# Masks ahead of the values' store, experts sooner, values moved in whole rows

### What is the reference?

```python
x = x + einsum('bct,bcd->bdt', x, W0[cond])              # layer 0
x = x + x @ W.T + lora(x, adapter_idx)                   # layer 1
# layer 2: q, k, v from x; q and k normed and rotated
k_blocks = k_blocks.at[blk, :, off, :].set(k)            # the new tokens go into
v_blocks = v_blocks.at[blk, :, off, :].set(v)            # the paged cache
k_all, v_all = k_blocks[block_tables], v_blocks[block_tables]
allowed = (kpos <= pos) & (kpos > pos - 128)             # window of 128 keys
p = softmax(where(allowed, q @ k_all * SCALE, -inf))
x = x + (p @ v_all) @ Wo.T
x = x + einsum('bsi,bio->bso', x, W3[id]) + b3[id]       # layer 3
```

### Which lines change?

All 32 masks are issued ahead of the first store of values: six before SyncE waits for the writer blocks, 26 after the writer blocks' store. The first unit's values go out and back in two parts, of four and of seven sequences. The other two units go out as whole rows, keys and values together, into `kv_rows`, and the values alone are read back. Experts 0 to 7 are issued in one run, ahead of the second unit's way back, and experts 8 to 15 ahead of the third's. GpSimd's third patch waits for the first patch in place of the first unit's store. TensorE waits for the parts that a pair needs.

```diff
--- before.py
+++ after.py
@@ -38,6 +38,7 @@
 PU = tuple(s * WB for s in SEQS)
 UCOL = (0, PU[0], PU[0] + PU[1])
 FLAT = B * WB
+VALUES = ((0, 0, 4), (0, 4, 7), (1, 11, 11), (2, 22, 10))
 UNIT_OF = [b // SEQS[0] for b in range(B)]
 NW = 3
 NWI = B * NW
@@ -114,7 +115,8 @@
     with ctx:
         wr_rows = nc.dram_tensor("wr_rows", [ROWS, 2 * KV], F32).ap()
         wr_blocks = wr_rows.rearrange("(p o) c -> p (o c)", o=BLOCK)
-        v_rows = nc.dram_tensor("v_rows", [NU, P, BLOCK, KV], F32).ap()
+        v_rows = nc.dram_tensor("v_rows", [P, BLOCK, KV], F32).ap()
+        kv_rows = nc.dram_tensor("kv_rows", [NU - 1, P, BLOCK * 2 * KV], F32).ap()
         mask_rows = nc.dram_tensor("mask_rows", [P, KEYS + LAST], BF16).ap()
 
         cst = sb("cst", [P, cols.width])
@@ -288,7 +290,7 @@
             "span_squared", "span_mask_ready", "span_mask_written", "shifts_ready"))
         s_mask = [sem(f"masks_loaded{i}") for i in range(B // MB)]
         s_vz = sem("v_tails_zeroed")
-        s_vo, s_v = [sem(f"values_out{u}") for u in range(NU)], [sem(f"values_back{u}") for u in range(NU)]
+        s_vo, s_v = [sem(f"values_out{i}") for i in range(len(VALUES))], [sem(f"values_back{i}") for i in range(len(VALUES))]
         s_kt, s_ktk = sem("k_turned"), sem("k_turned_kept")
         s_qtr, s_qt = sem("q_turned"), sem("q_turned_kept")
         s_sc, s_mx, s_exp, s_ri, s_pn = (sem(n) for n in ("scores_ready", "max_ready", "exp_ready", "inverse_ready", "probs_ready"))
@@ -369,11 +371,13 @@
                 x = sp.value_load(shift_i[0:1, b:b + 1], min_val=0, max_val=LAST)
                 sp.dma_start(mask[:, b, :], mask_rows[:, bass.ds(x, KEYS)]).then_inc(s_mask[b // MB], 16)
 
+            for b in range(6):
+                load_mask(b)
 
             for kv in range(2):
                 sp.wait_ge(s_perm[NU, kv], 1)
             sp.dma_start(wr_blocks, blkw[0:NWI, :]).then_inc(s_base, 16)
-            for b in range(2 * MB):
+            for b in range(6, B):
                 load_mask(b)
             sp.wait_ge(s_ids, 16)
 
@@ -383,7 +387,9 @@
 
                         u = b // 8
                         sp.wait_ge(s_kt, 4 * (u + 1))
-                        sp.wait_ge(s_vo[u], 16)
+                        for i, part in enumerate(VALUES):
+                            if part[0] == u:
+                                sp.wait_ge(s_vo[i], 16)
                 else:
                     sp.wait_ge(s_l3, (b - NE) // B4 + 1)
                 e = sp.value_load(ids_i[0:1, b:b + 1], min_val=0, max_val=EXPERTS - 1)
@@ -391,42 +397,45 @@
                     .then_inc(s_we[b % NE // B4], 16)
 
 
-            def values_out(u):
+            def values_out(i):
+                u, b0, n = VALUES[i]
                 sp.wait_ge(s_patch[u], 16)
-                sp.dma_start(v_rows[u, 0:PU[u]], by_o[u][0:PU[u], :, 1, :]).then_inc(s_vo[u], 16)
-
-            def values_back(u):
-                sp.wait_ge(s_vo[u], 16)
                 if u == 0:
+                    slots = slice(WB * b0, WB * (b0 + n))
+                    sp.dma_start(v_rows[slots], by_o[u][slots, :, 1, :]).then_inc(s_vo[i], 16)
+                else:
+                    sp.dma_start(kv_rows[u - 1], blkp[u][:, :]).then_inc(s_vo[i], 16)
+
+            def values_back(i):
+                u, b0, n = VALUES[i]
+                sp.wait_ge(s_vo[i], 16)
+                if i == 0:
                     sp.wait_ge(s_vz, 2)
-                    for i in ((0, 0), (0, 1)):
-                        sp.wait_ge(s_perm[i], 1)
-                b0, b1 = SEQS[0] * u, SEQS[0] * u + SEQS[u]
-                src = v_rows[u, 0:PU[u]].rearrange("(b j) o c -> (j o) b c", j=WB)
-                for i in range(2):
-                    b = b0 + (b0 + i) % 2
-                    main, tail, lo = (KB, 0, KB) if i else (0, P, 0)
-                    sp.dma_start(Vm[:, b:b1:2, :], src[main:main + P, b - b0::2, :]).then_inc(s_v[u], 16)
-                    sp.dma_start(Vt[lo:lo + KB, b // 2:(b1 - 1 - i) // 2 + 1, i, :], src[tail:tail + KB, b - b0::2, :]).then_inc(s_v[u], 16)
+                    for kv in range(2):
+                        sp.wait_ge(s_perm[0, kv], 1)
+                b1, slots = b0 + n, slice(WB * (b0 - SEQS[0] * u), WB * (b0 - SEQS[0] * u + n))
+                if u == 0:
+                    src = v_rows[slots].rearrange("(b j) o c -> (j o) b c", j=WB)
+                else:
+                    src = kv_rows[u - 1][slots, :].rearrange("(b j) (o k c) -> (j o) b k c", j=WB, o=BLOCK, k=2)[:, :, 1, :]
+                for h in range(2):
+                    b = b0 + (b0 + h) % 2
+                    main, tail, lo = (KB, 0, KB) if h else (0, P, 0)
+                    sp.dma_start(Vm[:, b:b1:2, :], src[main:main + P, b - b0::2, :]).then_inc(s_v[i], 16)
+                    sp.dma_start(Vt[lo:lo + KB, b // 2:(b1 - 1 - h) // 2 + 1, h, :], src[tail:tail + KB, b - b0::2, :]).then_inc(s_v[i], 16)
 
             values_out(0)
-            for b in range(2 * MB, 2 * MB + 4):
-                load_mask(b)
+            values_out(1)
             values_back(0)
-            for b in range(4):
+            values_back(1)
+            values_out(2)
+            for b in range(8):
                 expert(b)
-            values_out(1)
-            for b in range(2 * MB + 4, 3 * MB):
-                load_mask(b)
-            values_back(1)
-            for b in range(4, 8):
-                expert(b)
-            values_out(2)
-            for b in range(3 * MB, B):
-                load_mask(b)
             values_back(2)
+            values_out(3)
             for b in range(8, NE):
                 expert(b)
+            values_back(3)
             nxt = NE
             for g in range(NT):
                 while nxt < B and (nxt - NE) // B4 <= g - 1:
@@ -527,7 +536,7 @@
             patch(0)
             patch(1)
 
-            pool.wait_ge(s_vo[0], 16)
+            pool.wait_ge(s_patch[0], 16)
             patch(2)
             pool.wait_ge(s_eidi, 1)
             pool.wait_ge(s_l1, 4)
@@ -1111,8 +1120,9 @@
                     pe.wait_ge(s_ktk, 7)
                 if p % 2 == 0 and p:
                     pe.wait_ge(s_ot, p // 2)
-                pe.wait_ge(s_v[UNIT_OF[2 * p]], 64)
-                pe.wait_ge(s_v[UNIT_OF[2 * p + 1]], 64)
+                for i, (_, b0, n) in enumerate(VALUES):
+                    if b0 <= 2 * p < b0 + n or b0 <= 2 * p + 1 < b0 + n:
+                        pe.wait_ge(s_v[i], 64)
                 for j in range(2):
                     b = 2 * p + j
                     for tail in range(2):
```

### What does the profiler show before the change?

How to read it: one execution, slowest core, us unless ns; L and a number is a source line. 1 busy time by engine, 2 the same in 40 slices (tenths; PEclk the granted TensorE clock), 3 DMA queues, 4 the chain that set the end, 5 groups by cost and what they waited for, 6 DMA issues and landing times.

```text
span 160.6 us, 4138 instructions
## 1 busy us (share of the span) xinstructions
PE 119.0 (74%) x1418; PEld 92.3 (57%) x1418; DVE 97.1 (60%) x318; ACT 80.1 (50%) x233; POOL 63.4 (39%) x65
## 2 busy tenths in 40 slices
PE   7669999989989486683599820497006999999762
PEld 7558858888465176462478520295005777867641
DVE  0599868477998822599519900740018769899361
ACT  3124295665233639977159720436004567888300
POOL 6677605704784500053605610262004756454000
PEclk9956999999999999789569995569755599999999
DMA  3985999989983374649875588733987888862100
GB/s 102 223 268 156 348 422 365 292 314 402 389 268 124 92 241 141 174 107 293 249 243 146 158 234 224 215 75 86 270 267 218 242 248 266 271 183 97 37 33 33
DMA packets 34333, 34.19 MB, mean 213 GB/s; under 512 B 9482, under 2 KB 32398, under 8 KB 33055
## 3 DMA queue, kind: packets, MB, share of 16 engines
q1 hardware_dynamic: 31369, 20.57, 45.7%
q0 software_dynamic: 2528, 12.82, 21.7%
q10 hardware_dynamic: 416, 0.56, 1.1%
HBM read 31.39 MB, written 6.64 MB: 237 GB/s over the span
## 4 chain that ended last, share of the span: by engine, by line
SPq 25%; PE 25%; DMA 17%; issue 13%; DVE 9%; POOL 4%; ACT 3%; another core or an unknown queue 2%; POOLq 1%; DVEq 0%
DMA v_rows<-blkp 7%; SPq L370 6%; SPq L369 5%; DMA blkp<-wr_rows,patch_i 4%; SPq L410 4%; POOL wr_rows L514 3%; SPq L389 3%; PE bank L1137 3%; SPq L390 3%; PE bank L1148 3%; PE bank L996 3%; DMA lens_i<-in_itok_B 3%; SPq L409 2%; PE bank L1003 2%; PE bank L1163 2%
## 5 line engine op out<-in xcount | busy, mean ns | idle before, releaser
L537 POOL TENSOR_TENSOR xin_m<-xin_m,ri 128x704 f32<-128x704 f32 x15 | 22.0, 1465 | 45.7 <-DVE ri L945 45.6
L689 ACT ACTIVATE xin_m<-kvn_m,nb 128x176 f32<-128x176 f32 x64 | 27.5, 438 | 18.2 <-DVE nb L932 18.2
L1083 PE MATMUL bank<-kt_m,natQ 32*64 32x176 f32 x256 | 15.6, 365 | 22.3 <-DVE nb L932 20.6
L975 DVE TENSOR_TENSOR blkp<-blkp,cst 128x512 f32<-128x512 f32 x16 | 14.9, 971 | 27.1 <-DMA blkp<-in_L_cond_W 27.1
L1083 PEld LDWEIGHTS bank<-kt_m,natQ 32*64 32x64 f32 x256 | 9.6, 153 | 26.5 <-issue 25.6
L932 DVE CUSTOM_DVE_ANT_0 kvn_m<-bank,mask_m 128x176 f32<-128x176 f32 x64 | 18.0, 336 | 7.7 <-PE bank L1083 6.3
L699 ACT COPY x_m<-bank 128x512 f32<-128x512 f32 x16 | 9.4, 585 | 15.0 <-PE bank L1095 12.5
L514 POOL DMA_INDIRECT wr_rows<-kvn_m,row_i x8 | 10.6, 1321 | 8.0 <-DVEq L888 5.9
L689 ACT ACTIVATION_READ_ACCUMULATOR xin_m<-kvn_m,nb 128x1 f32 x64 | 12.4, 194 | 0.0
L1095 PE MATMUL bank<-cst,xin_m 128*128 128x128 f32 x64 | 11.4, 307 | 0.7 <-POOL xin_m L537 0.7
L1137 PE MATMUL bank<-w_m,WoT 128*128 128x128 f32 x64 | 11.0, 324 | 1.0 <-DVE w_m L964 0.9
(11 more groups left out here) (194 smaller groups left out, 267.2 us busy)
## 6 DMA issues: line engine op xcount, KB each, us to landing
blkp<-in_L_cond_W SPq DMA_DIRECT2D x32, 256.0 KB, 3.6
v_rows<-blkp SPq DMA_DIRECT2D x2, 968.0 KB
wr_rows<-blkp SPq DMA_DIRECT2D x1, 1536.0 KB, 8.2
mask_m<-mask_rows SPq DMA_DIRECT2D x32, 44.0 KB
vm_m<-v_rows SPq DMA_DIRECT2D x4, 320.0 KB, 3.9
xin_m<-in_x SPq DMA_DIRECT2D x2, 512.0 KB
out<-wq_m SPq DMA_DIRECT2D x8, 128.0 KB, 2.5
v_rows<-blkp SPq DMA_DIRECT2D x1, 880.0 KB
```

The lines of the kernel that those rows point to most:

```text
L537: pool.tensor_tensor(e_, e_, ri[:, p % 2, :].unsqueeze(2).broadcast_to([P, 4, KEYS]), ALU.mult).then_inc(s_pn, 1)
L689: act.activation(pr_seq(n % 2, u, j), S[:, n % 2, u, j, :], ACT.Exp, bias=nb[:, n % 2, 2 * u + j:2 * u + j + 1], scale=-1.0, accum_out=rs[ ...
L975: tt(w_, w_, ident.unsqueeze(1).broadcast_to([P, B4, P]), ALU.add).then_inc(s_wx, 1)
L1083: i_ = mm(bank[2 + (2 * p + u) % 3][GS * T * k:GS * T * k + GS * T, j * KEYS:(j + 1) * KEYS], QT[h, b // B4, b % B4, :], KT[h, b, :], star ...
```

### What were the times without the change?

| what | value |
|---|---|
| median of 3 runs | 160.92 us (160.25 to 162.71) |
| the profiled execution: its own time | 162.41 us |
| the profiled execution: its span in the trace | 160.6 us |
| TensorE busy, share of the span | 119.0 us, 74% |
| VectorE busy | 97.1 us, 60% |
| ScalarE busy | 80.1 us, 50% |
| GpSimd busy | 63.4 us, 39% |
| moved by DMA | 34.19 MB, mean 213 GB/s |
| chain that ended last, share of SyncE's issues | 25% |

### What did the forecast say?

The prediction took the kernel, where the change acts, to be bounded by the third layer's expert weights arriving late. With 1.5 us lost, 8.8 and 11 gained, about 18.5 us, it forecast 142.5 us, range 137 to 149 us.

### Did it help?

Run time went down by 8.7%.

The changed kernel takes 146.36 us (median of 3 runs, 145.96 to 147.77) against 160.92 us (160.25 to 162.71): ratio 0.9135, 95% interval 0.8988 to 0.9283. Ratios and intervals leave out executions that took over 1.5% more than the fastest of the same kernel. The profiled execution of after took 146.36 us with a span of 144.6 us. That of before, at 162.41 us and a span of 160.6 us, was 1.5 us above its median, so spans differ by 16.0 us and medians by 14.6 us.

What follows compares the result with a forecast made beforehand.

Steps and rivals of the forecast that it cites:

- Both halves: SyncE's queue ahead of the expert weights: all masks leave this stretch, and experts 0 to 7 go out back to back.
- sit out the second unit's store: SyncE before the change: waits 10.46 us for this store ahead of experts 4 to 7, then issues eight masks, 10.33 us.
- The second wait: VectorE ahead of its second addition of the identity into four experts: the wait of 8.8 us disappears.
- The first wait: VectorE's first addition: experts 0 to 3 land near 85 us, the addition starting about 1.5 us later than at 83.58.
- experts 0 to 7 then go out back to back from about 74: SyncE's issues: these experts leave from about 74 us, behind a 2 MB whole-row store taken as 10 us.
- The third addition: VectorE's wait for experts 8 to 11: they land near 101 us; of 13.22 us some 2 remain, 11 gained.
- The work behind it: Everything behind VectorE's third addition: stays as it was.
- The sum: Whole kernel: 1.5 us lost, 8.8 and 11 gained, about 18.5 us in all.
- The other side: Rival: doubled bytes make each store twice 10.46 us, third addition stays at 120, about 163 us; no chance of its own.

### Why was the prediction right, and where a step missed?

The main cause of the outcome is that the weights of experts 8 to 11 are in by 105.3 us in place of 120.0 us. VectorE adds the identity into four experts at a time, in order with its work for the pairs, and the third of these additions waits for experts 8 to 11. The kernel ends 39.3 to 40.8 us after that addition starts, in the kernel before, the changed one and five variants that shift it between 103.4 and 116.7 us. The forecast, 142.5 us by a third addition near 101 us, named this wait; 146.36 us lies in its range of 137 to 149 us.

**Both halves are needed.** The sequences are held as three units, and each unit's values are stored to DRAM and read back through the queue in which SyncE issues masks and experts as well. The forecast said that masks out of the stretch and experts issued back to back make the weights come sooner. That held, in a stronger form than it was put. With the experts' old order put back the kernel took 159.03 us, with 16 masks at their old places 157.85 us; each half alone keeps only 2 to 3 us of the 14.6. The forecast had SyncE sit out the second unit's store, 10.46 us, and then issue eight masks. The trace of the kernel before shows otherwise: SyncE issued four masks (6.67 us) while that store was on its way and waited 1.2 us for it, its only wait for a store of values. The masks filled the stores' time. With the masks gone and the old order kept, SyncE stood 15.9 us for the second and third unit's stores, and expert 8 left 16.0 us later than in the changed kernel. With the experts moved and 16 masks back, twelve of them (15.8 us) stood in front of the weights, and it left 15.4 us later. Only with both does SyncE spend these two stores' time on issuing weights, and expert 8 leaves at 92.7 in place of 113.6 us. The first unit's store it still waits out, 9.2 us.

**The second wait.** VectorE's wait ahead of the second addition was to disappear, 8.80 us, and it did.

**The first wait, mis-sized.** The first addition was to start 1.5 us late, near 85 us; it started at 89.60, 6.0 us late. The step that failed is "experts 0 to 7 then go out back to back from about 74": they went out from 78.37. The prediction had not priced that the third patch, GpSimd's gather that is let go sooner, reads its 16 KB rows in the same microseconds as the first unit's store. With that patch put behind the store again, the second part of the store, which the experts wait for, was in by 69.39 in place of 74.58 us, the experts left at 74.52 and the time was 144.86 us (ratio to before 0.9026, 0.8961 to 0.9092, which overlaps the changed kernel's interval). Without the last eight masks but with the patch beside the store, the second part was not in before 74.91 us. The Trainium skill, in "DMA: Bandwidth & Descriptors", section "Queues, rings and completion order", says that each DMA engine goes round the queues that have work for it, a packet at a time; the longer landing of the store beside GpSimd's gather agrees with that. The rest of that wait is in the main the 2 MB store in front: with experts 0 to 3 issued ahead of it the wait fell from 8.15 to 0.64 us. The Trainium skill says in the same section of "DMA: Bandwidth & Descriptors" that an engine consumes the descriptors of one queue in order, and the trace agrees: the first addition started at 84.81 in place of 89.60 us, with the experts issued 1.2 us sooner.

**The third addition.** It was to start near 101 us with some 2 us of wait left; the wait was 2.15 us, and the start 105.26. The late leaving of the experts explains only part of these 4 us: with the patch put behind the store, they left 3.9 us sooner and the third addition started 1.8 us sooner, at 103.43. In both kernels the 16 DMA engines were busy all the time ahead of it (a share of about 1.0, where before the change it was 0.50 to 0.83 from 80 to 110 us), and the weights of expert 8 took 12.6 and 11.4 us from issue to the addition, 6.4 us before the change. The forecast had no term for that. What sets this length stays open: with about half the bytes in the stores of the second and third unit the share was lower, 0.77 to 0.90, and the third addition came no sooner, at 107.49 us. That taking away the first wait brings nothing by itself is seen in the run with experts 0 to 3 ahead: its first wait all but vanished, its third grew to 8.99 us, and it took 150.84 us.

**The work behind it.** It was to stay as it was; it became 1.3 us shorter. Before, TensorE had no work from about 112 us on while VectorE waited, and its granted clock was 0.50 (1.2 GHz) from about 116 to 126 us; after, it was 1.00 (2.4 GHz) from the third addition to the end. In the four kernels in which VectorE waits about 9 us or more ahead of the third addition this part took 40.6 to 40.8 us, in the three with under 4 us 39.3 to 39.5. These 1.3 us were not forecast and made up for a part of the miss by luck.

**The sum.** Forecast 18.5 us. In the spans 16.0: the third addition came about 3.8 us later than meant, and the rest gave 1.3 back. In the medians 14.6, as the profiled execution of before, from whose rows the sum was made, was 1.5 us above its median.

**The other side.** The forecast's rival was that the doubled bytes of whole rows hold the experts back and the third addition stays at 120 us; it came at 105.26. The stores of whole rows took 7.9 and 10.4 us to land against 10.46 us for the second unit's values alone before the change, and with values alone in the changed kernel it took 148.53 us, not less. That whole rows bring something is not shown; the intervals overlap.

Not tried: the split of the first unit's values into two parts and the six masks put where SyncE waited for the writer blocks were not undone alone, so what they are worth is not shown. Open, too, is what makes the first scores 3.3 us later after the change (67.94 in place of 64.60 us). The 16 masks put back did not bring them back (68.69). In the run with experts 0 to 3 ahead, whose program is the same up to there, they came at 70.76 us, so a part of it may be the spread between executions.

### What carries over to other kernels?

Where one queue issues everything in order, ask of each block of issues what wait it is hiding. Taking a block away can leave the same time as a bare wait, so that neither of two edits gains much alone (2 to 3 us each here) and both together gain 14.6 us; price such pairs together. Find the one wait after which the rest takes a nearly constant time (39.3 to 40.8 us here), and judge every edit by when that wait ends, not by the sum of waits. And a transfer released sooner on another queue can hold up the one that is in the way, as the third patch did here.

### What did the runs show that I had not expected?

A mask of 44 KB costs SyncE 1.2 us of issue or more (32.16 us for 26 of them, 10.33 us for eight), so by that 32 small transfers take some 40 us of the issuing queue. It is the time of their issue that stood in the way: with 16 masks put back, the twelve that no wait hid took 15.8 us, and expert 8 left 15.4 us later. The first part of the first unit's store landed 10.5 us after its issue beside a gather from GpSimd's queue and behind all masks, 6.0 us without the gather, and 5.3 us with the gather but eight masks fewer. And 2 MB in whole rows, 7.9 and 10.4 us to landing, went no slower than 968 KB in pieces of 512 bytes, for which SyncE's chain in the kernel before shows 10.46 us.
